# Attention with a running maximum on one core: the first item's score maxima taken from two banks by one instruction

**Profiler page.** How to read it: one execution, slowest core, us unless ns; L and a number is a source line. 1 busy time by engine, 2 the same in 40 slices (tenths; PEclk the granted TensorE clock), 3 DMA queues, 4 the chain that set the end, 5 groups by cost and what they waited for, 6 DMA issues and landing times.

```text
span 255.9 us, 4603 instructions
## 1 busy us (share of the span) xinstructions
PE 200.2 (78%) x1352; PEld 108.3 (42%) x1352; DVE 157.3 (61%) x376; ACT 125.7 (49%) x258; POOL 55.8 (22%) x76
## 2 busy tenths in 40 slices
PE   0462796786999929889969998999699989974653
PEld 0331532421654513366525446654345544443431
DVE  4423276779465695858656588677677945236652
ACT  2121123110465633765551895564379577975090
POOL 5741410400591200010223001130510122001230
PEclk9999579875599976999995999999999999999595
DMA  5678994175643173057215602932182021000011
GB/s 195 226 257 133 152 174 65 31 127 108 127 51 105 24 130 36 5 117 102 76 42 117 73 1 62 168 87 62 39 128 26 3 85 41 3 0 4 1 41 41
DMA packets 19758, 20.90 MB, mean 82 GB/s; under 512 B 2460, under 2 KB 16950, under 8 KB 19478
## 3 DMA queue, kind: packets, MB, share of 16 engines
q1 hardware_dynamic: 18198, 16.81, 34.7%
q0 software_dynamic: 672, 3.02, 3.3%
q10 hardware_dynamic: 864, 0.79, 2.3%
HBM read 8.83 MB, written 1.07 MB: 39 GB/s over the span
## 4 chain that ended last, share of the span: by engine, by line
PE 52%; DVE 19%; issue 7%; ACT 4%; POOL 1%; DVEq 0%; ACTq 0%; POOLq 0%
PE oacc L1215 11%; PE abank L1188 9%; PE bpair L1203 8%; PE fbank L1156 5%; DVE mx L812 5%; PE ebank L1273 3%; PE fbank L1166 3%; PE fbank L1145 2%; PE ebank L1246 2%; PE fbank L1137 2%; DVE hf L768 2%; PE ebank L1265 2%; DVE kr L805 2%; DVE hq L767 1%; PE abank L1203 1%
## 5 line engine op out<-in xcount | busy, mean ns | idle before, releaser
L812 DVE TENSOR_REDUCE mx<-abank 128x1 f32<-128x401 f32 x128 | 71.2, 572 | 29.3 <-PE abank L1188 28.2
L623 ACT ACTIVATE pT<-bpair 128x512 f32<-128x512 f32 x112 | 60.7, 594 | 29.6 <-PE bpair L1203 29.0
L1188 PE MATMUL abank<-kst,qst 97*128 97x401 bf16 x128 | 46.2, 366 | 9.7 <-DVE mx L812 8.4
L1215 PE MATMUL oacc<-pT,vaug 128*32 128x256 f32 x512 | 42.2, 402 | 1.0 <-ACT pT L623 1.0
L1203 PE MATMUL bpair<-qst,kst 100*128 100x256 bf16 x224 | 35.5, 282 | 1.0 <-issue 1.0
L1188 PEld LDWEIGHTS abank<-kst,qst 97*128 97x128 bf16 x128 | 12.7, 100 | 39.3 <-DVE mx L812 20.0
L1156 PE MATMUL fbank<-wa,cT 128*128 128x256 f32 (+1 forms) x64 | 22.0, 483 | 6.9 <-DVE kr L805 5.4
L1203 PEld LDWEIGHTS bpair<-qst,kst 100*128 100x128 bf16 x224 | 21.5, 100 | 10.6 <-issue 2.6
L427 POOL TENSOR_TENSOR rs<-rs,minus_half 128x2 f32<-128x2 f32 x6 | 4.3, 718 | 75.7 <-DVE rs L768 75.7
L1215 PEld LDWEIGHTS oacc<-pT,vaug 128*32 128x32 f32 x512 | 10.6, 109 | 19.5 <-ACT pT L623 9.7
L1145 PE MATMUL fbank<-cT,wa 128*128 128x401 f32 x40 | 15.7, 514 | 3.9 <-DVE kr L805 2.2
(11 more groups left out here) (187 smaller groups left out, 262.7 us busy)
## 6 DMA issues: line engine op xcount, KB each, us to landing
kst<-kp SPq DMA_DIRECT2D x48, 128.0 KB, 4.9
qst<-qp SPq DMA_DIRECT2D x54, 64.0 KB, 2.5
cT<-ctxT_dram SPq DMA_DIRECT2D x6, 401.0 KB, 3.3
xs<-x_dram SPq DMA_DIRECT2D x6, 256.0 KB, 2.9
w1f<-w1T_dram POOLq DMA_DIRECT2D x1, 1024.0 KB, 5.0
w2f<-w2T_dram POOLq DMA_DIRECT2D x1, 1024.0 KB, 7.2
xres<-x_dram SPq DMA_DIRECT2D x4, 256.0 KB, 2.6
wa<-w_attn_dram SPq DMA_DIRECT2D x1, 768.0 KB, 6.1
```

The source lines that it names most:

```text
L623: nc.scalar.activation(pT[:, u % 2, half * 512:(half + 1) * 512], bank, ACT.Exp).then_inc(p_done, 1)
L812: nc.vector.tensor_reduce(mx[:, t * HEADS + h:t * HEADS + h + 1], abank[w % 2][:, 0:CH], AX.X, ALU.max).then_inc(mx_done, 1)
L1188: mm(abank[w % 2][:, 0:CH], qst[p][0:ROWS_A, h, t * P:(t + 1) * P], kst[p][0:ROWS_A, h, 0:CH], start=True, stop=True).then_inc(a_filled, 1)
L1215: last = mm(oacc[32 * s:32 * s + VW, g * TOK:(g + 1) * TOK], vaug[p][:, t, 4 * g + s], pT[:, u % 2, s * TOK:(s + 1) * TOK], start=(t == 0) ...
```

**Timings so far.**

| what | value |
|---|---|
| median of three executions | 259.46 us (257.89 to 259.50) |
| profiled execution, its own time | 257.87 us |
| its span | 255.9 us, granted TensorE clock 0.896 of full |
| TensorE matmul busy | 200.2 us (78%) |
| VectorE busy | 157.3 us (61%) |
| ScalarE busy | 125.7 us (49%) |
| all row maxima (VectorE, L812) | 128 instructions, 71.2 us, 572 ns each |
| their matmuls (TensorE, L1188) | 128 instructions, 46.2 us, 366 ns each |
| chain that ended last | TensorE 52%, VectorE 19%, issue 7%, ScalarE 4% |

**Task.**

```python
q = (x @ wq.T).reshape(B, L, NH, HD)          # x = rmsnorm(layernorm(x)) * w
k = (memory_tokens @ wk.T).reshape(B, M, NH, HD)
v = (memory_tokens @ wv.T).reshape(B, M, NH, HD)
attn = jnp.einsum('blhd,bmhd->bhlm', q, k) * scale
attn = jnp.where(memory_mask[:, None, None, :], attn, -jnp.inf)
attn = jax.nn.softmax(attn, axis=-1)
attn = jnp.nan_to_num(attn, nan=0.0)
out = jnp.einsum('bhlm,bmhd->blhd', attn, v).reshape(B, L, C)
out = out @ wo.T
gate = jax.nn.sigmoid(x @ wg.T)
...
x = x + jnp.tanh(g_xattn[0]) * gate * out
x = x + jnp.tanh(g_ffn[0]) * ffn(layernorm(x))   # x, W1, b1, h, W2, b2 rounded to 4 bits and so on
```

**Patch.** Item 0's units are now filled and reduced in pairs. Pair q takes units 2q and 2q + 1; even pairs go to the two banks `apair` (the old `abank`, now allocated as one), odd pairs to `bpair`. One reduction over the last axis of a [128, 2, 401] operand writes both columns of `mx`. TensorE fills pair q once pair q - 2 is reduced. The later items keep single units. Where the pairs are issued among the other products and operations changes with them: one pair now stands between the two halves of the gate rows.

```diff
-        abank = [ps(f"abank{n}", [P, 512], F32) for n in range(2)]
+        apair = ps("apair", [P, 2, 512], F32)
+        abank = [apair[:, n] for n in range(2)]
         bpair = ps("bpair", [P, 2, 512], F32)
...
+        def pair_of(q):
+            return apair if q % 2 == 0 else bpair
...
+            def first_maxima(first, last):
+                for q in range(first, last):
+                    t, h = unit(2 * q)
+                    dve.wait_ge(a_filled, 2 * q + 2)
+                    nc.vector.tensor_reduce(mx[:, t * HEADS + h:t * HEADS + h + 2], pair_of(q)[:, :, 0:CH], AX.X, ALU.max
+                                            ).then_inc(mx_done, 2)
...
             scale_rows(1)
-            maxima(0, 0, 4)
+            first_maxima(0, 2)
             dve.wait_ge(wall_done, 1)
...
             nc.vector.reciprocal(cst[:, 4:6], cst[:, 2:4]).then_inc(scales_done, 1)
-            maxima(0, 4, 5)
+            first_maxima(2, 4)
             q_rest(1)
-            maxima(0, 5, 9)
+            first_maxima(4, 5)
             k_rest(1, 0)
-            maxima(0, 9, 13)
+            first_maxima(5, 7)
             k_rest(1, 1)
-            maxima(0, 13, 16)
+            first_maxima(7, 8)
             new_maximum(0, 0)
             maximum_parts(0, 0)
-            maxima(0, 16, 32)
+            first_maxima(8, 16)
             new_maximum(0, 1)
             maximum_parts(0, 1)
...
+            def first_scores(first, last):
+                for q in range(first, last):
+                    if q % 8 == 0:
+                        pe.wait_ge(qst_in[q // 8], MOVES)
+                        pe.wait_ge(kst_in[q // 8], MOVES)
+                        pe.wait_ge(bias_in[q // 8], 16)
+                    after(pe, mx_done, 2 * (q - 1))
+                    for e in range(2):
+                        t, h = unit(2 * q + e)
+                        mm(pair_of(q)[:, e, 0:CH], qst[0][0:ROWS_A, h, t * P:(t + 1) * P], kst[0][0:ROWS_A, h, 0:CH],
+                           start=True, stop=True).then_inc(a_filled, 1)
...
-            scores_for_maxima(0, 0, 0, 2)
+            first_scores(0, 2)
             x_transposed(1, v_done, KT)
-            scores_for_maxima(0, 0, 2, 4)
-            q_heads(1, 1, lambda: scores_for_maxima(0, 0, 4, 5))
-            scores_for_maxima(0, 0, 5, 7)
+            first_scores(2, 3)
+            q_heads(1, 1, lambda: first_scores(3, 4))
+            first_scores(4, 5)
             k_heads(1, 1, 0, qr_done, 2)
-            scores_for_maxima(0, 0, 7, 10)
+            first_scores(5, 7)
             k_heads(1, 1, 1, kr_done, 3)
-            scores_for_maxima(0, 0, 10, HALF)
-            gate_rows(0, 0, kr_done, 4)
-            scores_for_maxima(0, 0, HALF, HALF + 4)
+            first_scores(7, 8)
+            gate_rows(0, 0, kr_done, 4, lambda: first_scores(8, 9))
+            first_scores(9, 10)
             m_transposed(0, 0, gate_done, 1)
-            scores_for_maxima(0, 0, HALF + 4, A_TURNS)
+            first_scores(10, 16)
             m_transposed(0, 1, mp_done[0], 1)
             step(0, 0, finish=False)
```

More of the change, by code:

```diff
@@ L621, in probabilities @@
                     sc.wait_ge(b_filled, 2 * (i * B_TURNS + u) + half + 1)
-                    bank = abank[half][:] if deep and u % 2 == 1 else bpair[:, half]
+                    bank = abank[half] if deep and u % 2 == 1 else bpair[:, half]
                     nc.scalar.activation(pT[:, u % 2, half * 512:(half + 1) * 512], bank, ACT.Exp
```

**Effect.** Change in run time: -1.1%.

The changed kernel takes 255.55 us (median of 20 executions, 253.43 to 257.73); the kernel before takes 258.35 us on the same chips (20 executions, 256.23 to 262.39). The ratio is 0.9885, with a 95% interval of 0.9858 to 0.9912: 1.15% faster, about 3.0 us. The profiled execution of the changed kernel took 255.45 us, with a span of 253.5 us and a mean granted clock of 0.902.

A forecast was written before the change was run, and what follows sets the result against it. VectorE was taken to bound the end of item 0's last maxima. The terms 1.8 + 1.4 - 1.2 + 0.2 = 2.2 us, less 0.4, gave 1.8 us saved and 257.7 us, with 255.9 to 259.8 holding it 8 times in 10.

The forecast's parts named there:

- within 1%: Whole kernel: time within 1% of the kernel before, chance 0.66; faster by over 1% had 0.25, slower 0.09.
- What bounds the place: End of item 0's second half: VectorE sets it, so savings before the first turn reach the kernel's end nearly whole.
- The length of a pair: Item 0's wide reductions: one pair takes 0.97 us, and pairs that follow each other 0.90 us.
- The second half's reductions: Item 0's last sixteen maxima: eight pairs at 0.90 us take 7.2 us, a saving of 1.8 us.
- the deeper second wait on a pair: Deduction from the whole sum: 0.4 us taken off the 2.2 us for a deeper second wait.
- The start of the second half: First pair filled in the middle of the gate rows: VectorE can start it about 1.4 us earlier.
- The step that failed: Third pair behind the transposes of the first half's maxima, which wait for the gate's activation: 1.2 us given back.
- The first half: Item 0's first half: first key product about 1.3 us later, won back by fewer TensorE waits; 0.2 us gained.
- the prediction's strongest case against itself: Late query rest not won back, gate rows move 1.3 us, clock low longer into item 0's turns: 261 us.

The follow-up runs named there:

- second trace: The kernel before, run again unchanged for its trace: 258.44 us (10 executions), ratio 1.0005.
- The second traces of the two kernels: The kernel before and the changed kernel, each run again unchanged: 258.44 us, ratio 1.0005, and 256.31 us, ratio 0.9913.

**Why the prediction was right in its direction and too small.**

The main cause of the measured gain is the second pair of banks, not the instruction that gives the change its name. With the four banks alone, single reductions and the old order, the kernel was 0.83% faster than before (0.9917, interval 0.9875 to 0.996), beside 0.87% for the whole change on the same chip (0.9913, 0.9872 to 0.9953). With the wide instruction on two banks it was 2.7% slower (1.0266, 1.0161 to 1.0371).

How the banks did it is only in part shown. From the end of the small operations on the first half's maxima to the end of item 0's last reduction the kernel before took 10.47 us (second trace) and the kernel with four banks alone 7.72 us. Of these 2.75 us, 1.22 us are the sixteen reductions closing up (9.02 to 7.80 us), since TensorE refills a bank while others are read. The rest is the idle time ahead of them, 1.44 us, which went in traces whose gate rows (the eight matmuls of the gate product) ran at the full clock, 1.99 us where they had taken 3.36 us. An estimate from these rows: with gate rows of 1.99 us the kernel before would have idled about 0.1 us (1.44 less 1.37). So nearly half of the saving hangs on where the clock was low, and that the banks moved it there is not shown.

The prediction was 257.7 us, with a range from 255.9 to 259.8, and gave "within 1%" a chance of 0.66. Measured were 255.55 us, a ratio of 0.9885 (0.9858 to 0.9912). The direction held, the size did not (1.8 us were forecast, about 3.0 us came), and the time lies below the range.

- **What bounds the place.** That VectorE sets the end of item 0's second half, and that what is saved there arrives "nearly whole", held for item 0: the last transposes came 3.38 us earlier and item 0 ended 3.10 us earlier. Of the two profiled spans 2.4 us are left, since the clock's falls lay differently in items 1 and 2 (-1.29 and +1.12 us) and in the tail (+0.87 us).
- **The length of a pair.** It was estimated at 0.97 us, with starts 0.90 us apart; it took 0.99 us, with starts 0.90 us apart at the full clock. The Trainium skill, "VectorE: DVE Perf Modes", in its section on the TRN2 errata, gives 120 cycles plus one per element for VectorE reading PSUM, at 0.96 GHz. An estimate from it is 543 ns for 401 and 960 ns for 802 elements. The traces agree within 6% and 3%: 572 ns and 988 ns.
- **The second half's reductions.** A saving of 1.8 us was predicted, with another 0.4 us taken off the whole for "the deeper second wait on a pair". Measured were 9.02 to 7.69 us, 1.33 us saved, which is near the two terms together. But the wide instruction was credited with it, and it was hardly that: sixteen single reductions on four banks took 7.80 us. The prediction had seen that two banks keep single reductions from closing up, and had their 0.96 us for two back to back; eight times that is 7.7 us, so its own rows gave nearly the whole saving to the banks. Start to start, two single reductions on four banks took 0.96 us at either clock; a wide one took 0.90 us at the full clock, and 1.03 us on average at the low one (54.37 to 57.45 us, three starts), where its two banks take longer to refill (0.85 us where it was 0.51 us). On two banks at the low clock the round through a bank is 1.19 us for two units, 0.59 of reduction, 0.53 of refill and the handover; with four banks the refill lies beside other reductions.
- **The start of the second half.** It was to come 1.4 us earlier; the idle time of 1.5 us went altogether. The reason given was the pair in the middle of the gate rows. With the gate rows in one piece the idle time did not come back, and with four banks alone and the old order it was gone too. In these two kernels the gate rows ran at the full clock: 1.99 us where they took 3.36 and 3.44 us in the two traces of the kernel before.
- **The step that failed.** It is a term of the sum, 1.2 us taken off for a wait: "The third pair stands behind the transposes of the first half's maxima, which still wait for the gate's activation; I give back 1.2 us there." Nothing was given back. In the kernel before, the transposes started 1.60 us behind the gate rows, and this was read as the wait for the activation. But the activation had ended at 53.25 us, 0.96 us before the transposes started at 54.21 us. In TensorE's order four units stood between, and two of them waited 0.50 us for VectorE, that is, for a bank. The rows, of TensorE and under them of ScalarE in the kernel before, stand behind this list. In the kernel after the wait for the activation is 0.44 us, and VectorE has pairs to reduce meanwhile. Without this term the same sum gives 3.0 us, which is what was measured. That the other terms then fit is partly luck: the 1.8 us were put down to the wide instruction and the 1.4 us to the pair in the middle of the gate rows, and the saving came without either. The rest of the distance between 257.7 and 255.55 us is the starting point: the sum was taken from 259.46 us, the median of three executions, where twenty of them have 258.35 us, 1.1 us less.
- **The first half.** Predicted were 0.2 us gained, with the first key product 1.3 us later and that won back. Counted from the scale factors' operation, the first key product started 2.04 us later (3.63 us where it was 1.59 us). The small VectorE operation behind the first half's last maximum still started earlier, at 10.20 us where it was 10.64 us, so the delay was won back; that operation then took 0.76 instead of 0.23 us, and the half came out even. The second traces of the two kernels have 10.91 and 11.20 us.
- **The clock.** It stood only in the prediction's strongest case against itself: the gate rows move back, the clock stays low longer and the time is 261 us. That did not come. In the gate rows it went the other way. From 48.45 to 51.70 us the granted clock was 0.54 of 2.4 GHz in the kernel before (second trace) and 1.00 in the kernel after and with four banks alone. What moved it is not settled. The Trainium skill, "TensorE: Matmul & The Clock Gate", Part 1, says "the default state is throttled, and activity releases the throttle". These traces agree in part: the clock came back during the busy first turns of item 0, but with two banks it fell at 48 us, after TensorE had been busy 3.48 of 6 us (42 to 48 us), and with four banks alone it did not, after 3.70 of 6 us. That difference is slight, and it doesn't order the falls: in the changed kernel the clock fell at 53.9 us, after 4.19 of 6 us (47.8 to 53.8 us). No run changed only the activity.

The rows of the kernel before on which the step that failed rests, TensorE and under it ScalarE, ahead of the transposes at 54.21 us:

```profile
52.45 0.51 PE L1188 MATMUL abank<-kst,qst 97*128 97x401 bf16 x2
53.45 0.83 PE L1188 MATMUL abank<-kst,qst 97*128 97x401 bf16 x2 [0.50 <-DVE mx L812]
```

```profile
52.65 0.60 ACT L602 ACTIVATE gate<-fbank 128x512 f32<-128x512 f32 x1 [3.75 <-PE fbank L1166]
```

Of the kernels on four banks, no two could be told apart in time on the same chip, so what the wide instruction and the order add to the banks stays open.

**What to carry to other kernels.**

Where one engine fills a bank and another empties it, read the round through one bank (fill, handover, read, handover) from the trace before widening an instruction: here, with two banks and a refill of 0.53 us in a round of 1.19 us, more banks were the gain, and a wider instruction on the same banks was a loss. An operation that sits late in a queue may wait for something ahead of it in the same queue; look for the nearest wait in program order before putting its delay down to the producer of its operand. A saving in a prologue shifts everything behind it, and the clock's falls with it, so single traces can differ by a microsecond there with the same instructions.

**What the runs showed beside.**

A small VectorE operation on 16 columns of SBUF (`mold<-mstate,firstneg`) took 0.76 us in the kernel after, starting at 49.03 us, and 0.23 us in the kernel before. In the kernel after, a GpSimd subtraction was under way from 48.80 to 49.75 us, and the small operation ended 0.04 us behind it. The four other traces of kernels with the new order ahead of the gate rows show the same: 0.69 to 0.76 us, ending 0.02 to 0.04 us behind the subtraction. With four banks alone and in the kernel before GpSimd had ended or nearly ended first, and it took 0.23 us. GpSimd's timeline in the kernel after and, under it, in the second trace of the kernel before, where the small operation started at 49.31 us:

```profile
48.80 0.95 POOL L485 TENSOR_TENSOR kp<-kr,kp 128x401 bf16<-128x401 f32 x1 [1.56 <-DVE kr L810]
```

```profile
48.31 0.96 POOL L480 TENSOR_TENSOR kp<-kr,kp 128x401 bf16<-128x401 f32 x1 [0.56 <-issue]
```

The reductions that read PSUM did not lengthen beside GpSimd: those from 45.12 and 46.02 us in the kernel after had GpSimd busy for most of their length (45.18 to 47.24 us) and took 0.98 us like the others. That the two engines get in each other's way at SBUF is argued from these rows, not shown by a run.
